# Layer 0 of a graph network: the compare of source rows and the loads one chunk further ahead, and wide rows of 256 floats without keys

## The diff under test

The compare moves in VectorE's order from the start of chunk k (for chunk k+2) to behind the messages of chunk k (for chunk k+3), ahead of the group sums. SyncE issues the loads of the edge attributes first, and a chunk's stores one turn of its loop later. The wide rows leave the keys out and are 256 floats wide; for that ScalarE copies layer 0's sums a second time, without the keys, and VectorE makes the carry of layer 0 twice, with keys and without.

```diff
-AT = (0, SLOTS[0], SLOTS[0] + SLOTS[1])
-GROUP_ROW = sum(SLOTS)
+WIDE = (GRP * FEAT, SLOTS[1], SLOTS[2])
+AT = (0, WIDE[0], WIDE[0] + WIDE[1])
+GROUP_ROW = sum(WIDE)
...
-        rows = pair("rows", [P, K * GRP * HID])
+        rows = pair("rows", [P, max(K * SLOTS[1], K * (SLOTS[0] + WIDE[0]))])
...
             def store(layer, n, k):
                 j, f = k % 2, SLOTS[n]
                 of = rows[j][:, 0:K * f].rearrange("p (k f) -> p k f", k=K)
-                sp.wait_ge(layer["rows"], k + 1)
+                sp.wait_ge(layer["rows"], (2 if layer is L0 else 1) * (k + 1))
                 if layer is not L2:
                     sp.dma_start(d_sum_t[n][:, chunk(k), :], of).then_inc(layer["stored"][j], 16)
-                sp.dma_start(d_grp_t[:, chunk(k), AT[n]:AT[n] + f], of).then_inc(layer["stored"][j], 16)
+                if layer is L0:
+                    of = rows[j][:, K * f:K * (f + WIDE[0])].rearrange("p (k f) -> p k f", k=K)
+                sp.dma_start(d_grp_t[:, chunk(k), AT[n]:AT[n] + WIDE[n]], of).then_inc(layer["stored"][j], 16)
...
-            for k in range(CHUNKS):
+            for k in range(CHUNKS + 1):
+                if k + 2 < CHUNKS:
+                    load0(k + 2)
                 if k + 4 < CHUNKS:
                     load_all(k + 4)
-                if k + 2 < CHUNKS:
-                    load0(k + 2)
-                store(L0, 0, k)
+                if k:
+                    store(L0, 0, k - 1)
...
-            add_carry(0, d_a0[:, :], group_carry[:, 0:SLOTS[0]])
+            add_carry(0, d_a0[:, :], keyed_carry[:, :])
...
                 act.activation(rows[k % 2][:, 0:K * size].rearrange("p (c q) -> p c q", c=K),
                                scanned[:, 0:size * (K + 1)].rearrange("p (q c) -> p c q", c=K + 1)[:, 1:, :],
                                ACT.Copy).then_inc(layer["rows"], 1)
+                if layer is L0:
+                    sums = scanned[:, 0:size * (K + 1)].rearrange("p (j f c) -> p j f c", j=GRP, c=K + 1)
+                    act.activation(rows[k % 2][:, K * size:K * (size + WIDE[0])]
+                                   .rearrange("p (c j f) -> p c j f", c=K, j=GRP),
+                                   sums[:, :, 0:FEAT, 1:].rearrange("p j f c -> p c j f"),
+                                   ACT.Copy).then_inc(layer["rows"], 1)
...
-                dve.wait_ge(layer["rows"], k)
+                dve.wait_ge(layer["rows"], (2 if layer is L0 else 1) * k)
...
             def layer0(k):
                 j, i = k % 2, k // 2
-                if k + 2 < CHUNKS:
-                    above_rows(k + 2)
                 dve.wait_ge(L0["got"][j], GOT * (i + 1))
                 messages(L0, j, i, FEAT, FEAT, lambda g, n: x_src[:, k * K + 4 * g:k * K + 4 * g + n, :])
+                if k + 3 < CHUNKS:
+                    above_rows(k + 3)
                 dve.wait_ge(L0["reduced"], 4 * k + 4)
                 group_sums(L0, 0, k, part_sum[j][:, :, :], FEAT, 3)
...
+            above_rows(2)
             counted = {CHUNKS * n // 5: n - 1 for n in range(1, 5)}
```

More of the change, by code:

```diff
@@ L231, in bass_gnn_resnorm @@
         group_carry = sb("group_carry", [P, GROUP_ROW])
+        keyed_carry = sb("keyed_carry", [P, SLOTS[0]])
         heads = sb("heads", [P, REL])
@@ L1519, in sum_carry @@
                 dve.wait_ge(group_back_done, n + 1)
-                dve.tensor_scalar(group_carry[:, AT[n]:AT[n] + SLOTS[n]], ps_turn[:, 384:384 + SLOTS[n]],
+                sums = ps_turn[:, 384:384 + SLOTS[n]]
+                if layer is L0:
+                    m = step(dve.tensor_scalar(group_carry[:, 0:WIDE[0]].rearrange("p (j f) -> p j f", j=GRP),
+                                               sums.rearrange("p (j f) -> p j f", j=GRP)[:, :, 0:FEAT],
+                                               same_grp[:, 0:1], None, ALU.mult))
+                    dve.wait_ge(prep, m)
+                dve.tensor_scalar(keyed_carry[:, :] if layer is L0 else group_carry[:, AT[n]:AT[n] + SLOTS[n]], sums,
                                   same_grp[:, 0:1], None, ALU.mult).then_inc(carry_ready, 1)
@@ L1663, in views @@
             def views(s):
-                return [nr[s][:, :, AT[n]:AT[n] + SLOTS[n]].rearrange("p c (j q) -> p c j q", j=GRP)[:, :, :, 0:f]
+                return [nr[s][:, :, AT[n]:AT[n] + WIDE[n]].rearrange("p c (j q) -> p c j q", j=GRP)[:, :, :, 0:f]
                         for n, f in enumerate((FEAT, HID, FEAT))]
```

## The program it belongs to

```python
# x (100000, 16); src, dst (50000,), dst sorted; edge_attr (50000, 16); edge_type (50000,) in 0..7
def layer0(x, edge_attr, W_e, b_e, bias, src, dst):
    ew  = (edge_attr @ W_e + b_e).reshape(E, 16, 16)
    msg = einsum('ei,eio->eo', x[src], ew)
    cnt = segment_sum(ones, dst)
    return segment_sum(msg, dst) / maximum(cnt, 1)[:, None] + bias

def rgcn(x, src, dst, edge_type, W, root, bias):     # 8 relations
    out = x @ root + bias
    for r in range(8):
        mask = edge_type == r
        out += segment_sum(x[src] * mask[:, None], dst) \
               / clip(segment_sum(mask, dst), 1)[:, None] @ W[r]
    return out

x = layernorm(x + layer0(...))
h = relu(rgcn(x, W1, root1, b1))                      # 16 -> 32
x = layernorm(x + rgcn(h, W2, root2, b2))             # 32 -> 16
```

## Baseline

| | before |
|---|---|
| median of 3 runs, us | 2234.01 (2229.03 to 2237.73) |
| profiled execution, us | 2238.26 |
| its span, us | 2236.4 |
| mean granted TensorE clock | 0.692 |
| busy share PE / DVE / ACT / POOL | 53% / 59% / 39% / 65% |

### Its profile

One profiled execution on the slowest core, in us unless ns is written; L12 is line 12 of the kernel. 1 busy time (PEld: TensorE's weight loads), 2 busy tenths in 40 slices (PEclk: granted clock), 3 DMA queues, 4 the chain that ended last, 5 costly groups with the idle time before them and its releaser, 6 DMA issues.

```text
span 2236.4 us, 17732 instructions
## 1 busy us (share of the span) xinstructions
PE 1186.0 (53%) x4882; PEld 736.2 (33%) x4882; DVE 1309.1 (59%) x2408; ACT 879.9 (39%) x1821; POOL 1448.1 (65%) x1394
## 2 busy tenths in 40 slices
PE   3545665656556144444444415555555541567776
PEld 1222232223223044444444412222222210455555
DVE  5666656665666456666666634545555552466666
ACT  3444454545445134444444324444444421122222
POOL 5777767775000377777777727777777774777771
PEclk9877888878888555555555556666666665687788
DMA  5223434433432224443444431222222223454542
GB/s 182 61 57 69 110 78 87 106 79 87 99 72 53 49 54 105 100 104 103 102 106 105 105 103 29 38 37 38 37 37 37 37 38 74 101 124 115 128 116 61
DMA packets 243233, 180.27 MB, mean 81 GB/s; under 512 B 145172, under 2 KB 221282, under 8 KB 243034
## 3 DMA queue, kind: packets, MB, share of 16 engines
q1 hardware_dynamic: 176786, 139.46, 22.9%
q0 software_dynamic: 63664, 39.59, 11.7%
q10 hardware_dynamic: 2696, 0.23, 0.1%
HBM read 80.38 MB, written 102.37 MB: 82 GB/s over the span
## 4 chain that ended last, share of the span: by engine, by line
POOL 38%; PE 16%; issue 16%; DVE 16%; ACT 10%; DMA 3%; ACTq 1%; DVEq 0%; SPq 0%; POOLq 0%
POOL scratch L603 18%; POOL got L603 16%; PE ps_m L766 5%; ACT sign_out L956 5%; POOL arena L685 4%; DVE scanned L1417 4%; ACT rows L984 3%; PE ps_hist L716 3%; PE ps_m L893 2%; PE ps_hist L717 2%; DVE group_part L1402 2%; DVE arena L1255 1%; DMA arena<-group_sums,gidx 1%; ACT keep L975 1%; DVE part_sum L1438 1%
## 5 line engine op out<-in xcount | busy, mean ns | idle before, releaser
L603 POOL DMA_INDIRECT x_src<-in_x,src_i x392 | 395.0, 1008 | 147.5 <-issue 127.3
L603 POOL DMA_INDIRECT got<-group_sums,last_of_src x392 | 400.3, 1021 | 126.1 <-issue 124.1
L603 POOL DMA_INDIRECT scratch<-group_sums,last_of_src x392 | 394.9, 1007 | 124.3 <-issue 123.7
L766 PE MATMUL ps_m<-w,turned 128*128 128x512 f32 (+1 forms) x616 | 377.1, 727 | 28.5 <-ACT turned L1075 21.8
L956 ACT ACTIVATE sign_out<-ps_hist,arena 128x392 f16<-128x392 f32 x392 | 227.6, 585 | 190.1 <-PE ps_hist L717 188.0
L685 POOL DMA_INDIRECT arena<-group_sums,gidx x200 | 250.1, 1250 | 70.4 <-issue 58.9
L716 PE MATMUL ps_hist<-key_hi,arena 128*128 128x392 f16 x392 | 148.7, 379 | 253.0 <-DVE arena L1255 194.3
L1417 DVE TENSOR_TENSOR_SCAN scanned<-keep,group_part 128x240 f32<-128x240 bf16 (+1 forms) x448 | 259.2, 646 | 19.5 <-ACT rows L984 11.5
L1431 DVE TENSOR_TENSOR prod_both<-ps_m,x_src 128x1024 f32<-128x1024 f32 x112 | 121.9, 1089 | 236.5 <-PE ps_m L766 234.1
L811 PE MATMUL ps_turn<-ident,prod_both 128*128 128x128 f32 x224 | 60.9, 427 | 299.0 <-DVE prod_both L1581 299.0
L984 ACT ACTIVATE rows<-scanned 128x952 f32<-128x952 f32 (+2 forms) x84 | 190.6, 2269 | 33.3 <-DVE scanned L1417 33.3
(11 more groups left out here) (222 smaller groups left out, 2185.4 us busy)
## 6 DMA issues: line engine op xcount, KB each, us to landing
group_sums<-rows SPq DMA_DIRECT2D x56, 896.0 KB
group_sums<-rows SPq DMA_DIRECT2D x56, 476.0 KB, 4.5
arena<-edge_src SPq DMA_DIRECT2D x28, 896.0 KB, 9.0
group_sums<-rows SPq DMA_DIRECT2D x28, 448.0 KB
x_src<-in_x,src_i POOLq DMA_INDIRECT x392
got<-group_sums,last_of_src POOLq DMA_INDIRECT x392
scratch<-group_sums,last_of_src POOLq DMA_INDIRECT x392
x_src<-in_x SPq DMA_DIRECT2D x20, 280.0 KB
```

What stands on the lines that cost most here:

```text
L603: pool.indirect_dma_start(out=to[:, t, :], out_offset=None, in_=table, in_offset=bass.IndirectOffsetOnAxis(ap=of[:, k * K + t:k * K + t + ...
L766: mm = pe.matmul(ps_msg[g % 2][:, cols * t:cols * (t + at_once)], turns[:, g * P:(g + 1) * P], w[:, t:t + at_once, :], start=True, stop=True)
```

## A guess before measuring

Layer 0's loop through three engines was taken to bound the kernel: 2234 less 60 (regular chunks), less 40 (relation chunks), plus 2 (last chunk's extra copy, second carry) gives 2136 us, range 2090 to 2185.

## Measured

Run time went down by 4.2%.

| | before | after |
|---|---|---|
| median, us | 2232.02 (2229.03 to 2237.73, 4 runs) | 2138.37 (2137.57 to 2144.41, 4 runs) |
| ratio to before | | 0.9583, 95% interval 0.9556 to 0.9611 |
| profiled span, us | 2236.4 | 2135.9 |
| mean granted TensorE clock | 0.692 | 0.701 |

The account below looks back on a forecast made before the run.

Parts of the forecast that it names:

- The saving counts in full: End of layer 0: its savings shorten the kernel one for one, since GpSimd's three carry adds wait 275.4 us for stored rows.
- The loop of a regular chunk: Layer 0, search to compare through three engines: 13.6 + 1.75 + 4.0 = 19.4 us against about 22.5, saving about 60 us.
- The order: Compare ahead of the group sums in layer 0: their 4.1 us run beside the next search instead of before it.
- The second copy: ScalarE in layer 0, between the signs that pace TensorE: adds 1.75 us to the loop of a regular chunk.
- Relation chunks: Seven layer 0 chunks beginning with relation work on VectorE, some 8 us each: 6 us saved in each, about 40 in all.
- my terms: Layer 0 savings taken per chunk: 3 us for a regular chunk, 6 us for one beginning with relation work.
- The loads: Layer 0: the padding copy's load wait, 146.3 us over 24 chunks, would replace the compare unless the loads move too.
- The other side: Layer 0: delayed signs hold the loop, overlap gains nothing, 28 copies of 1.75 us add whole: 2283 us; slower given 0.05.
- The wide rows: Node stage: wide rows 1.5% shorter were taken to gain nothing.

## Afterwards

### Why the prediction was right

**What made the kernel faster is the place of the compare in VectorE's order, with the loads of the edge attributes moved ahead as well.** In each chunk of layer 0 the search on TensorE waits for a compare on VectorE. It used to stand behind the group sums of the chunk before, and it now stands ahead of them. With the new order of the compare, the loads and the stores alone, and the wide rows left as they were, the kernel took 2097.4 us, 136 us less than before; a regular chunk (one without work on the relation counts) fell from 22.67 to 16.87 us. The change as a whole takes 2138.4 us, because of ScalarE's second copy: moved to a place where ScalarE idled, it left the time at 2096.3 us.

**The saving counts in full.** I said that what layer 0 saves comes off the end one for one, since the next layer's gathers wait for its stored rows. GpSimd's first carry add, which follows the last store of layer 0, came 93.7 us earlier in the profiled executions, and the medians differ by 94 us. That the two agree to a microsecond is luck: the profiled executions differ by 100.5 us.

**The loop of a regular chunk.** I forecast 19.4 us; it measured 19.25 on average over 16 chunks. Two of its terms were too small and nearly cancelled, so that closeness is luck too, and the mechanism is what was right:
- The order was taken to save what the group sums take, 4.1 us (4.9 as the forecast applied it, since it set a loop of 13.6 + 4.0 = 17.6 us without the copy against an estimated mean of 22.5). It saves 5.80 us. Over four regular chunks the granted TensorE clock is 0.88 before and 1.00 with the new order alone. In the chain of these four chunks the first search product of a tile took 0.51 us eight times before and 0.34 us every time then, and the products behind the first four search tiles took 1.83 to 3.08 us, 2.50 on average, where they take 1.82 then. The two lines of before, from one chunk:

```profile
378.57 0.51 PE ps_hist L716
...
380.10 3.08 PE ps_m L766 x4
```

  The search tiles up to these products and the products together are 1.4 us a chunk, which with the 4.1 of the group sums is 5.5 of the 5.80 us. TensorE's shorter waits went with a higher clock, and the forecast had no term for that.
- The second copy was priced at its own 1.75 us. Its own part of the chain is 1.60 us, but it costs 2.38 us a chunk in the new order (19.25 against 16.87) and 2.36 us in the old (25.03 against 22.67). The rest is nearly all TensorE's clock. TensorE waits for the sign behind ScalarE's copies, 3.13 us with the second copy and 1.52 us without. Over regular chunks the granted clock falls from 1.00 to 0.91. And products 3, the two products at the end of the chunk, right behind the copy, took 1.66 us on average over four chunks where they take 0.98 without it, which is 0.68 of the 0.78 us. The higher level is 2.4 GHz and the lower one 1.2. The wait with the copy and without, one chunk each:

```profile
344.71 0.34 PE L722 MATMUL ps_hist<-key_hi,arena 128*128 128x392 f16 x1 [3.13 <-ACT sign_out L962]
```

```profile
323.92 0.34 PE L717 MATMUL ps_hist<-key_hi,arena 128*128 128x392 f16 x1 [1.52 <-ACT sign_out L957]
```

  "TensorE: Matmul & The Clock Gate" of the Trainium skill says of this in Part 1 that the lower clock is the default state and that activity releases it; the rows agree: the granted clock rose with the wait for the compare taken out of the loop, and fell with the copy put into it, in either order (1.00 to 0.91, and 0.88 to 0.82). No run held the clock fixed, so that it is the clock that takes these last 0.7 us is read from the durations and the granted clock, not tried by itself.

**Relation chunks.** I took 6 us for each of seven chunks that begin with relation work, 42 in all. Chunks 11, 16 and 22 saved 6.1 us on average. Chunk 4 instead became 3.4 us longer (27.3 to 30.7 us; 29.0 with the new order alone). There VectorE and TensorE hand the relation carries back and forth, and TensorE waits for them with its next products. Before, the compare ran beside these products, from 177.2 to 178.7 us, while they took from 177.2 to 181.0: it held up nothing, and in its new place it stands in the chain with 1.45 us. Chunks 1 to 6, four of which have relation work, together saved 21.0 us where my terms give 30. The surplus of the 16 regular chunks (3.4 us each where I took 3, 7 us in all) made up for most of that, which is luck once more.

**The loads.** I said that the padding copy's load waited to the same moment as the compare and would take its place if it weren't moved too. With the compare moved and SyncE's loads and stores put back the kernel took 2160.3 us, 22 us more than with both, and the load of the attributes stands in its chain with 6.5 us. With SyncE's new order alone it took 2235.8 us against 2233.7: nothing. So the 146.3 us of waits for that load had no price before, and a price of 22 us once the compare was out of the way. That price was measured with the second copy in its place, behind which the load was issued; no run tells what it is without the copy.

**The other side.** I named, as the strongest way to a slower kernel, that the signs, delayed by the copy, hold the loop wherever the compare stands, 2283 us. With the copy alone and the old order the kernel took 2291.9 us, so the price of the copy was real; but the compare did hold the loop, and with the copy moved behind the last sign the same work takes 2096.3 us, as little as the new order without the copy (2097.4).

**The wide rows.** I took nothing for 256 floats instead of 260 in the node stage, and that held within 2 us: 361.9 us from its first gather to the end before, 360.5 after. What I had not counted are the last stores of each layer into the wide rows: GpSimd adds a carry to the rows at the end of each layer, and waits for that store first. The last such store of layer 2, of the kernel before and then of the kernel after:

```profile
1863.06 6.35 DMA group_sums<-rows
```

```profile
1766.61 3.74 DMA group_sums<-rows
```

Layer 0's took 6.01 and then 4.43 us, layer 1's 7.59 and then 6.51 us; with the 2.6 us of layer 2 that is 5.3 us of the gain, of which 3.7 lie behind the first carry add. Three kernels with rows of 260 floats have 5.5 to 6.4 us for layer 2's, the four with 256 floats 3.74 to 3.75. The rest of the 6.8 us behind layer 0 lies in gathers of layers 1 and 2, whose span differs by as much between kernels that share all of that code (526.6 and 523.0 us for layer 1), and isn't a gain that can be told from chance. From the first carry add to the end the three kernels with 260 floats took 1480 to 1486 us and the four with 256 took 1472 to 1481, so the whole gain behind layer 0 is no larger than these spreads, and no run has the narrower rows alone.

### What to carry to other kernels

Where engines hand work around a loop, look for what an in-order engine does ahead of the item that the others wait for, and put that item first; then look for the wait that ended just before the old one, since moving only the first of a tied pair leaves part of the gain behind. Work added to a third engine can cost next to nothing in the place where it idles and more than its own time in the place that paces the loop: here the same 28 copies held up the end of layer 0 by 5 us in the one place and by 48 us in the other. A wait's sum in a list is not its price; the run that takes it away alone tells it.

### What the runs showed of the hardware

- A wait of TensorE can cost more than its length. A copy of 1.60 us on another engine, in a loop of 16.9 us, cost 2.4 us a chunk, with the granted clock at 0.91 for 1.00. In the old order it cost as much, with 0.82 for 0.88. In a place where ScalarE idled it left the clock at 1.00 and the chunk at 16.88 us.
- The last store of 64 floats a row into rows of 1040 bytes, at offset 784, landed in 5.5 to 6.4 us (three kernels); into rows of 1024 bytes, at offset 768, a multiple of 256, in 3.74 to 3.75 us (four kernels). "DMA: Bandwidth & Descriptors" of the Trainium skill, in "How a descriptor splits into AXI transactions", says that a read which doesn't start at a multiple of 256 bytes begins its first transaction at the boundary below and pays for bytes it doesn't use. It speaks of reads, and these are writes; the direction agrees, but no run here separates the rows' pitch from the offset.
- GpSimd's gathers of layer 0 took 1048 ns on average after and 1008 before, 16 us more in all, at no cost, since GpSimd then waits 105 us for layer 0's stores anyway. It goes with the moved compare and not with the rows or the copy: 1035 to 1048 ns in the four kernels that have the compare behind the messages, 998 to 1008 in the three that have it in the old place. What slowed them there was not traced.
